# Six input slots in half-unit transfers, and the end of the statistics chain on GpSimd

## What was changed

CHUNKS goes from 3 to 2, so a transfer carries six jobs of a unit and not four; the layout of x and out in memory follows it, and each partition's run in a transfer grows from 7168 to 10752 bytes. There are six x slots, and three t buffers in place of four. SyncE issues, for each half unit, its store and then a load of the unit five ahead; that load waits for a store of one unit earlier. VectorE keeps the reciprocal and gives up the four operations behind it. ScalarE writes -mean and -0.5 (variance + eps) from PSUM to SBUF, ahead of the square root. GpSimd computes the Newton step (four operations) and the shift (one) from these, behind the addition of pair 3. The places of the first chain, of the statistics and of the reciprocal between the gates move, and those of the averages on TensorE move one pair earlier.

```diff
--- before.py
+++ after.py
@@ -29,15 +29,15 @@
 JOBS = STRIPS * GROUP_CH
 JOB = UNIT_IMAGES * PATCHES
 PAIRS = JOBS // 2
-CHUNKS = 3
+CHUNKS = 2
 CHUNK_JOBS = JOBS // CHUNKS
 CHUNK_PAIRS = CHUNK_JOBS // 2
 RUN = 512 // UNIT_IMAGES
 
-X_SLOTS = 5
+X_SLOTS = 6
 G_SLOTS = 2
 W_SLOTS = 2
-T_SLOTS = 4
+T_SLOTS = 3
 FIRST_IMAGES = 8
 PSUM_PAIRS = 3
 OWN, LEFT, RIGHT = range(3)
@@ -74,11 +74,16 @@
         bias = sb("bias", [P, 1])
         bias_plus_one = sb("bias_plus_one", [P, 1])
         eps = sb("eps", [P, 1])
+        minus_half_eps = sb("minus_half_eps", [P, 1])
 
         moments = sb("moments", [P, 2, UNIT_IMAGES, 2, BN // 2])
         offset = sb("offset", [P, UNIT_IMAGES, 2])
         square_sum = sb("square_sum", [P, UNIT_IMAGES])
         std = sb("std", [P, UNIT_IMAGES])
+        minus_half_var = sb("minus_half_var", [P, UNIT_IMAGES])
+        neg_mean = sb("neg_mean", [P, UNIT_IMAGES])
+        newton_a = sb("newton_a", [P, UNIT_IMAGES])
+        newton_b = sb("newton_b", [P, UNIT_IMAGES])
         rstd_raw = sb("rstd_raw", [P, UNIT_IMAGES])
         rstd = sb("rstd", [P, 2, UNIT_IMAGES])
         shift = sb("shift", [P, 2, UNIT_IMAGES])
@@ -89,7 +94,6 @@
         mean_ps, var_ps = averages[:, 0, 0:UNIT_IMAGES], averages[:, 1, 0:UNIT_IMAGES]
         scratch = ctx.enter_context(nc.psum_tensor("scratch", [P, 4, 128], fp32))
         offset_ps = scratch[:, 0, 0:2 * UNIT_IMAGES].rearrange("p (b e) -> p b e", e=2)
-        newton_a, newton_b = scratch[:, 1, 0:UNIT_IMAGES], scratch[:, 2, 0:UNIT_IMAGES]
 
         x_loaded = [[sem(f"x_loaded{s}_{c}") for c in range(CHUNKS)] for s in range(X_SLOTS)]
         x_stored = [[sem(f"x_stored{s}_{c}") for c in range(CHUNKS)] for s in range(X_SLOTS)]
@@ -105,6 +109,8 @@
         std_ready = sem("std_ready")
         coefficients_ready = sem("coefficients_ready")
         dve_step = sem("dve_step")
+        rstd_raw_ready = sem("rstd_raw_ready")
+        pool_step = sem("pool_step")
         g_ready = sem("g_ready")
         g_first_ready = sem("g_first_ready")
         half_convolved = sem("half_convolved")
@@ -153,22 +159,12 @@
                     load_taps(1)
             for u in range(UNITS):
                 ahead = u + X_SLOTS - 1
-                more = u >= 1 and ahead < UNITS
-                if u >= 1:
-                    store(u - 1, 1)
-                if more:
-                    load(ahead, 0)
-                if u >= 1:
-                    store(u - 1, 2)
-                if more:
-                    load(ahead, 1)
-                if u % 2 == 1 and u // 2 + 2 < GROUPS:
+                for c in range(CHUNKS):
+                    store(u, c)
+                    if u >= 1 and ahead < UNITS:
+                        load(ahead, c)
+                if u % 2 == 0 and u // 2 + 2 < GROUPS:
                     load_taps(u // 2 + 2)
-                store(u, 0)
-                if more:
-                    load(ahead, 2)
-            store(UNITS - 1, 1)
-            store(UNITS - 1, 2)
             for slot in range(X_SLOTS):
                 visits = (UNITS - slot + X_SLOTS - 1) // X_SLOTS
                 for c in range(CHUNKS):
@@ -190,6 +186,11 @@
 
             def root(u):
                 act.wait_ge(var_ready, u + 1)
+                if u >= 1:
+                    act.wait_ge(coefficients_ready, u)
+                nc.scalar.activation(neg_mean[:], mean_ps, ACT.Copy, scale=-1.0)
+                nc.scalar.activation(minus_half_var[:], var_ps, ACT.Identity,
+                                     scale=-0.5, bias=minus_half_eps[:, 0:1])
                 nc.scalar.activation(std[:], var_ps, ACT.Sqrt, bias=eps[:, 0:1]).then_inc(std_ready, 1)
 
             def normalize(u):
@@ -218,7 +219,7 @@
 
         @block.vector
         def _(dve):
-            STEPS = 6
+            STEPS = 2
 
             def statistics(u, images):
                 slot = u % X_SLOTS
@@ -255,27 +256,9 @@
 
             def invert_root(u):
                 dve.wait_ge(std_ready, u + 1)
-                nc.vector.reciprocal(rstd_raw[:], std[:]).then_inc(dve_step, 1)
-
-            def newton_product(u):
-                step_done(u, 3)
-                nc.vector.scalar_tensor_tensor(newton_a, var_ps, EPS, rstd_raw[:],
-                                               ALU.add, ALU.mult).then_inc(dve_step, 1)
-
-            def newton_correction(u):
-                step_done(u, 4)
-                nc.vector.scalar_tensor_tensor(newton_b, newton_a, -0.5, rstd_raw[:],
-                                               ALU.mult, ALU.mult).then_inc(dve_step, 1)
-
-            def correct_rstd(u):
-                step_done(u, 5)
-                nc.vector.scalar_tensor_tensor(rstd[:, u % 2], newton_b, 1.5, rstd_raw[:],
-                                               ALU.add, ALU.mult).then_inc(dve_step, 1)
-
-            def find_shift(u):
-                step_done(u, 6)
-                nc.vector.scalar_tensor_tensor(shift[:, u % 2], mean_ps, -1.0, rstd[:, u % 2],
-                                               ALU.mult, ALU.mult).then_inc(coefficients_ready, 1)
+                if u >= 1:
+                    dve.wait_ge(coefficients_ready, u)
+                nc.vector.reciprocal(rstd_raw[:], std[:]).then_inc(rstd_raw_ready, 1)
 
             def gate(u, p):
                 pair = u * PAIRS + p
@@ -293,6 +276,7 @@
             nc.vector.memset(edges, 0.0).then_inc(cleared, 1)
             gaps = weights[:].rearrange("p a v c k -> p (a v c) k")
             nc.vector.memset(gaps, 0.0).then_inc(cleared, 1)
+            nc.vector.memset(minus_half_eps[:], -0.5 * EPS)
             nc.vector.memset(eps[:], EPS).then_inc(cleared, 1)
             dve.wait_ge(constants_loaded, 64)
             nc.vector.tensor_scalar(bias_plus_one[:], bias[:], 1.0, None, ALU.add)
@@ -303,23 +287,16 @@
                 square_offsets(u)
                 sum_squares(u)
 
-            def second_chain(u):
-                invert_root(u)
-                newton_product(u)
-                newton_correction(u)
-                correct_rstd(u)
-                find_shift(u)
-
             statistics(0, range(UNIT_IMAGES))
             statistics(1, range(0, 3))
             first_chain(0)
             statistics(1, range(3, 7))
-            second_chain(0)
+            invert_root(0)
             statistics(1, range(7, UNIT_IMAGES))
             statistics(2, range(0, 3))
             first_chain(1)
             statistics(2, range(3, 7))
-            second_chain(1)
+            invert_root(1)
             statistics(2, range(7, UNIT_IMAGES))
 
             for u in range(UNITS):
@@ -328,24 +305,22 @@
                 if far < UNITS:
                     statistics(far, range(0, 3))
                 gate(u, 1)
-                if far < UNITS:
-                    statistics(far, range(3, 6))
-                gate(u, 2)
                 if near < UNITS:
                     first_chain(near)
                 if far < UNITS:
-                    statistics(far, range(6, 8))
+                    statistics(far, range(3, 5))
+                gate(u, 2)
+                if far < UNITS:
+                    statistics(far, range(5, 9))
                 gate(u, 3)
                 if far < UNITS:
-                    statistics(far, range(8, 11))
+                    statistics(far, range(9, 12))
+                if near < UNITS:
+                    invert_root(near)
                 gate(u, 4)
                 if far < UNITS:
-                    statistics(far, range(11, 14))
-                if near < UNITS:
-                    second_chain(near)
+                    statistics(far, range(12, 16))
                 gate(u, 5)
-                if far < UNITS:
-                    statistics(far, range(14, 16))
 
         @block.tensor
         def _(pe):
@@ -451,24 +426,44 @@
                     average_squares(u, half)
             for u in range(UNITS):
                 for p in range(PAIRS):
-                    if u + 2 < UNITS and p == 3:
+                    if u + 2 < UNITS and p == 2:
                         average_means(u + 2, 0)
-                    if u + 2 < UNITS and p == 5:
+                    if u + 2 < UNITS and p == 4:
                         average_squares(u + 2, 0)
                     convolve(u * PAIRS + p)
-                    if u + 2 < UNITS and p == 3:
+                    if u + 2 < UNITS and p == 2:
                         average_means(u + 2, 1)
-                    if u + 2 < UNITS and p == 5:
+                    if u + 2 < UNITS and p == 4:
                         average_squares(u + 2, 1)
             convolve(UNITS * PAIRS)
 
         @block.gpsimd
         def _(pool):
+            POOL_STEPS = 4
+
+            def step_done(u, n):
+                pool.wait_ge(pool_step, u * POOL_STEPS + n)
+
+            def coefficients(u):
+                pool.wait_ge(rstd_raw_ready, u + 1)
```

(15 more changed lines are left out.)

## The program it belongs to

```python
def _L0_conv_ref(x, kernel, alpha, bias):
    ch = x.shape[-1]
    rhs = kernel[:, :, None, :]
    conv = lax.conv_general_dilated(x, rhs, window_strides=(1, 1), padding='SAME', dimension_numbers=('NHWC', 'HWIO', 'NHWC'), feature_group_count=ch)
    gate = conv * alpha[0, 0] + bias[0, 0]
    return gate * x + x

def _gn(v, G=32, eps=1e-5):
    B_, H_, W_, C_ = v.shape
    g = v.reshape(B_, H_, W_, G, C_ // G)
    m = jnp.mean(g, axis=(1, 2, 4), keepdims=True)
    s = jnp.var(g, axis=(1, 2, 4), keepdims=True)
    return ((g - m) / jnp.sqrt(s + eps)).reshape(v.shape)

x = x + _L0_conv_ref(_gn(x), L0_conv_kernel, L0_conv_alpha, L0_conv_bias)
```

## Baseline

| what | value |
|---|---|
| median of 3 runs | 1003.38 us (993.36 to 1007.71) |
| the profiled execution, its own time | 998.62 us |
| its span in the profile | 996.8 us |
| TensorE matmul busy | 942.9 us (95%) |
| VectorE busy | 931.1 us (93%) |
| GpSimd busy | 808.8 us (81%) |
| ScalarE busy | 655.3 us (66%) |
| moved by DMA | 362.73 MB, mean 364 GB/s |

### One profiled run, no edit

The page is one execution under the profiler, slowest core; times in us unless marked ns, Lnnn a source line. Parts: engine busy times, 40 slices in busy tenths (PEclk is TensorE's granted clock), DMA queues, the critical chain, the costliest instruction groups (busy, mean ns, idle before and its releaser), DMA issues.

```text
span 996.8 us, 32329 instructions
## 1 busy us (share of the span) xinstructions
PE 942.9 (95%) x13824; PEld 619.5 (62%) x13824; DVE 931.1 (93%) x1989; ACT 655.3 (66%) x1178; POOL 808.8 (81%) x396
## 2 busy tenths in 40 slices
PE   0899999999999999999999999999999999999996
PEld 0566655666656666665665665666666666666675
DVE  6899999999999999999999999999999999999963
ACT  2566775766776766775765776766776766676670
POOL 0488887888888888887888887888888888888887
PEclk9999999999999999999999999999999999999998
DMA  8699999999999999999999999999999999999754
GB/s 352 262 362 384 376 369 368 383 387 387 382 368 381 380 381 385 384 371 367 369 371 383 375 389 376 376 382 387 381 382 388 391 376 372 384 379 378 284 204 199
DMA packets 60623, 362.73 MB, mean 364 GB/s; under 512 B 7104, under 2 KB 11328, under 8 KB 60480
## 3 DMA queue, kind: packets, MB, share of 16 engines
q1 hardware_dynamic: 60480, 360.67, 94.4%
HBM read 184.49 MB, written 176.16 MB: 362 GB/s over the span
## 4 chain that ended last, share of the span: by engine, by line
DVE 54%; DMA 27%; issue 8%; PE 5%; POOL 5%; SPq 0%; POOLq 0%; DVEq 0%
DVE moments L229 25%; DVE t L285 23%; DMA x<-x_in 16%; DMA out<-x 11%; POOL x L478 5%; PE conv L387 5%; DVE moments L248 1%; DVE scratch L262 1%; DVE scratch L267 1%; DVE rstd L272 1%; DVE rstd_raw L258 1%; DVE scratch L240 1%; DVE offset L240 0%; PE averages L354 0%; DVE square_sum L253 0%
## 5 line engine op out<-in xcount | busy, mean ns | idle before, releaser
L387 PE MATMUL conv<-g,weights 64*64 64x448 f32 (+1 forms) x12288 | 937.9, 450 | 13.2 <-DVE t L285 9.1
L478 POOL TENSOR_TENSOR x<-x,t 128x896 f32<-128x896 f32 x384 | 803.6, 2100 | 160.2 <-DVE t L285 159.5
L387 PEld LDWEIGHTS conv<-g,weights 64*64 64x64 f32 x12288 | 587.0, 133 | 308.7 <-issue 183.6
L200 ACT ACTIVATE g<-x,shift,rstd 128x336 f32<-128x336 f32 x1016 | 577.1, 662 | 221.5 <-DVE t L285 218.6
L229 DVE BATCH_NORM_STATS2 moments<-x 128x6 f32<-128x336 f32 x1024 | 453.5, 496 | 16.5 <-DMA x<-x_in 16.3
L285 DVE SCALAR_TENSOR_TENSOR t<-conv,bias_plus_one,g 128x896 f32<-128x896 f32 x384 | 436.7, 1137 | 21.2 <-PE conv L387 20.8
L354 PEld LDWEIGHTS averages<-moments,matrices 64*64 64x64 f32 x1024 | 50.0, 136 | 36.1 <-issue 18.8
L193 ACT ACTIVATE std<-averages,eps 128x16 f32<-128x16 f32 x64 | 17.5, 273 | 82.7 <-PE averages L354 82.7
L354 PE MATMUL averages<-moments,matrices 64*64 64x16 f32 x1024 | 46.2, 204 | 24.5 <-DVE moments L229 24.3
L187 ACT ACTIVATE weights<-taps,tap_scale 128x504 f32<-128x504 f32 x96 | 61.4, 704 | 0.0
L354 PEld LDWEIGHTS averages<-square_sum,matrices 64*64 64x64 f32 x512 | 32.3, 134 | 24.4 <-DVE square_sum L253 18.6
(11 more groups left out here) (11 smaller groups left out, 7.2 us busy)
## 6 DMA issues: line engine op xcount, KB each, us to landing
x<-x_in SPq DMA_DIRECT2D x192, 896.0 KB, 7.7
out<-x SPq DMA_DIRECT2D x192, 896.0 KB, 7.1
taps<-taps_in SPq DMA_DIRECT2D x32, 252.0 KB, 8.0
matrices<-matrices_in SPq DMA_DIRECT2D x1, 64.0 KB, 7.6
masks<-masks_in SPq DMA_DIRECT2D x1, 1.5 KB, 7.1
alpha<-alpha_in SPq DMA_DIRECT2D x1, 0.5 KB, 7.7
bias<-bias_in SPq DMA_DIRECT2D x1, 0.5 KB, 7.8
```

What stands on the lines that cost most here:

```text
L200: last = nc.scalar.activation(g[:, u % G_SLOTS, :, b, 1:1 + PATCHES], x[:, u % X_SLOTS, :, b, :], ACT.Identity, scale=rstd[:, u % 2, b:b + ...
L387: return nc.tensor.matmul(conv[pair % PSUM_PAIRS][into * HALF:(into + 1) * HALF, j, :, first:last], weights[inputs, u // UNITS_PER_GROUP % ...
L478: nc.gpsimd.tensor_tensor(xp, xp, tp, ALU.add).then_inc(pair_added, 1)
```

## Forecast, written ahead of the run

It took TensorE (14.6 to 14.7 us a unit) and the DMA as the limits left: 0.2 to 0.25 us in some 60 units saves 12 to 15 us, the last store returns 1 or 2; from 1003 us, 989 us, range 973 to 1004.

## Timing with the edit

Change in run time: -4.3%.

The kernel after takes 956.95 us (median, 955.87 to 958.07), the kernel before 999.69 us over the runs with it (993.36 to 1007.71). The ratio is 0.9569, with a 95% interval of 0.949 to 0.9647. The profiled execution took 958.07 us, its span is 956.2 us.

A forecast was written before the change was run, and what follows sets the result against it.

The forecast's parts named there:

- 980 us if the DMA could follow TensorE fully: Whole kernel: the forecast's faster case, 980 us in place of 989 us, if the DMA keeps up with TensorE.
- VectorE loses 0.75 us a unit: Repeated part: four operations behind the reciprocal leave VectorE, whose 14.7 us a unit falls to about 14.0 us.
- GpSimd just fits: Repeated part: GpSimd, at 12.6 us a unit, takes five operations of 0.2 to 0.3 us and ends near 14.0 us.
- The feared case: GpSimd's five operations cost 0.5 us each, it needs 15.2 us a unit, gates wait: 1015 us; slower by over 2%: 0.08.
- TensorE's floor of 14.6 us a unit: Repeated part: a unit's 192 convolution matmuls at 76 ns each, read from a stretch where nothing holds TensorE, bound it.
- the forecast 14.7 us: Repeated part: time of a unit after the change, set by TensorE's 14.6 to 14.7 us and the DMA.
- The DMA at its limit with a share of 0.99 at 382 GB/s: Repeated part: the DMA, already at share 0.99, would need 388 GB/s for a unit of 14.6 us.
- larger packets for one or two per cent: DMA transfers: packets half as long again and fewer transfers should give one or two per cent.
- The sixth slot ends the waits for loads: Repeated part: loads no longer wait for a store just issued, so VectorE's waits for loads, 1.34 us a unit, should go.
- The larger last store gives 1 or 2 us back: End of the kernel: the last store, larger by half, costs 1 or 2 us of the gain.
- 12 to 15 us less: Repeated part: the gain of 0.2 to 0.25 us in each of some 60 units, summed.

## Review

### Why the prediction was wrong

It forecast 989 us, with a range of 973 to 1004 us, and 980 us if the DMA could follow TensorE fully; the kernel took 956.95 us. That is 43 us less than the 999.69 us of before, where 14 us less were forecast. The direction and most of the mechanism were right. The limits of TensorE and of the DMA, which set the forecast, were not.

**The main cause.** The change took away two limits that stood close together, and let TensorE give the pace: a unit went from 14.88 to 14.17 us, and 63 units at 0.71 us less are the gain. One limit was VectorE's own work, 14.6 us a unit: that is the time of a unit with the new transfers alone, where the statistics wait for loads 0.3 us in the whole kernel. The other was the way in which loads and stores waited for each other, which added 0.3 us a unit on average. Without both a unit takes what TensorE takes, 14.2 us: it is busy for all of 200 us in the repeated part and makes up 89% of the chain of waits (the chain of work that ended last, followed back). The two parts were tried by themselves, beside a kernel before that took 1003.5 us there (the transfers are their number and order, the sixth slot, and three t buffers in place of four):

| | old transfers | new transfers |
|---|---|---|
| chain on VectorE, old places | 1003.5 us | 981.18 us |
| chain on GpSimd, new places | 1007.9 us | 956.95 us |

The last corner, 956.95 us, did not run beside the other three; the same kernel with thirds of a unit in place of halves did, and took 955.42 us. The three t buffers were not tried by themselves; in the kernel after VectorE's gates never wait for GpSimd's additions.

With the new transfers alone VectorE remained (78% of the chain of waits). With the chain on GpSimd alone the waits of the statistics for loads grew from 16.3 to 62.5 us and ate the whole gain. On top of the new transfers the same move gives its 24 us.

**VectorE loses 0.75 us a unit: right.** The prediction took the four operations between the reciprocal and the next gate off VectorE. The gate starts 0.15 us behind the reciprocal's start (505.51 and 505.66) where it was 1.00 us (513.85 and 514.85). The busy time fell from 931.1 to 889.2 us, 0.65 us a unit.

**GpSimd just fits: right.** The estimate of 0.2 to 0.3 us for each operation stands against 0.22 to 0.25 us, and five of them with the gaps between take 1.4 us (506.50 to 507.92). GpSimd is busy 190 of 200 us, 13.5 us a unit, and VectorE did not wait for it. The feared case of 0.5 us each and 1015 us did not come.

**TensorE's floor of 14.6 us a unit: the first step that failed.** The prediction divided 27.73 us of a tail piece of the chain by the 365 matmuls that the row names, 76 ns, and took 192 of them. But the count in a row of the chain is that of the pieces on the chain, not of all matmuls that ran in it: in the same 27.73 us the trace has 389, with the few that were under way at its edges. In that same tail of the kernel before the gates, with nothing else to wait for, start 2.30 us apart (920.03, 922.33, 924.63 us in the kernel after):

```profile
977.83 1.15 DVE L285 SCALAR_TENSOR_TENSOR t<-conv,bias_plus_one,g 128x896 f32<-128x896 f32 x1 [1.15 <-PE conv L387]
980.13 1.15 DVE L285 SCALAR_TENSOR_TENSOR t<-conv,bias_plus_one,g 128x896 f32<-128x896 f32 x1 [1.15 <-PE conv L387]
```

That is 13.8 us for six pairs, and a pair is 32 matmuls, 72 ns each. The 24 matmuls of averages in each unit, for which the floor had no term, add 0.4 us in the chain. So a unit comes to 14.2 us, and that is what the kernel after takes. The wrong count made the floor 0.8 us too long, and the missing averages hid half of it. The trace of before had the gates' times. The floor of 14.6 in place of 14.2 us is 0.4 of the 0.5 us between the forecast 14.7 us and the measured 14.17 us.

**The DMA at its limit with a share of 0.99 at 382 GB/s: the second step that failed.** The share went to 1.00 and the rate to 399 GB/s. So the share did not tell how much more there was, and the rate was what the kernel asked for: between 100 and 900 us no load of the kernel after waits for a store to land. The trace of before had already 420 GB/s while loads alone ran (stretch, its length, busy of TensorE, its weight loads, VectorE, ScalarE and GpSimd, clock, DMA share, GB/s), and 410 GB/s from 60 to 68 us:

```profile
20.00:35.00 15.00, 7.43 (x58) 4.49 (x58) 14.42 (x46) 7.84 (x15) 4.91 (x8) 1.00 1.02 420
```

The prediction looked to larger packets for one or two per cent, a term that no run shows; with transfers of a third of a unit, packets of 7168 in place of 10752 bytes, the kernel after took 955.42 us at the same 399 GB/s. The page "Perfetto Trace Analysis" of the Trainium skill, section Identifying the Most-Contended Engine, warns that the occupancy of the DMA engines misleads, and that TensorE's matmul busy time is no good measure while the busy share of its weight loads is one. This case's trace agrees with the first two: the DMA share is 0.99 and 1.00 at 382 and 399 GB/s, and matmul busy moved only from 95% to 96%. The busy share of the weight loads moved the right way, from 62% to 77%, but it is no measure of the rate here: with the old places TensorE did 0.4% fewer matmuls in 800 us, and the share was 70%. The page "DMA: Bandwidth & Descriptors" of the Trainium skill, section Specifications, puts the smallest transfer for full rate at 512 bytes; the pair of runs with 7168 and 10752 bytes agrees, as far as it goes.

**The sixth slot ends the waits for loads: right in the outcome, short in the reason.** It is the order of SyncE's list that counts, and the slot is what makes that order possible. In the old order a load waited for a store issued only a third of a unit before, and the next store stood behind it (294.3 us of such waits between 100 and 900 us). The sixth slot leaves that wait as it is, since in the old order the kernel then only loads one unit further ahead. With six slots and thirds but the old order the kernel took 1044.42 us, with the new order 955.42 us. With the new order and five slots it took 1554.26 us, since the loads then come too late in each unit and the statistics wait for them 498.4 us. Neither works alone. I had held, until the run, that the sixth slot would do by itself.

**The larger last store gives 1 or 2 us back: right and small.** From the start of the last gate to the end of the span it is 8.6 us (947.57 to 956.2) where it was 7.5 us (989.29 to 996.8).

**The sum.** From 1003 us, 12 to 15 us less and 1 or 2 us back are 989 to 993 us, so the forecast of 989 us stood at the edge of its own terms. The 980 us do not come out of them: 0.3 us (14.9 less 14.6) in 60 units are 18 us, and 1 or 2 us back make 986 or 987 us.

**The new places** had no term in the forecast. They are worth some 4 us with the chain on GpSimd (961.36 us with the old places, and 0.4% fewer matmuls in the same 800 us of the trace; the two kernels did not run beside each other), and with the Newton step still on VectorE they cost 29 us (1010.59 against 981.18 us), since more work then stands between two gates than the three PSUM buffers can cover. So they belong to the move of the chain.

What stays open: why a store in the old order with six slots takes 10.2 us to land (7.2 us in the kernel before, medians) although the rate is lower (348 against 382 GB/s), which may be what makes that kernel, at 1044.42 us, slower than the one with five slots at 1007.9 us; and how much of the 1554.26 us is the lower clock.

### What to carry to other kernels

Where two limits lie close together, as here (14.6 us a unit with the new transfers alone, 15.0 us with the chain on GpSimd alone), do not judge either change by its result alone: measure the pair. Set the forecast by the limit that is left. Read it from a stretch in which nothing else holds that engine, here the tail, and by how far apart the instructions start that take up its results; a count in a row of the chain is no count of what ran. In an issue list that runs in order, do not put a load that waits for a store issued just before it ahead of the next store. A further buffer pays when it lets each load wait for something long done. A full DMA share is no proof of a full DMA.

### What the runs showed of the hardware

- Near its top the share of the DMA engines hardly follows the rate: over 200 us it was 0.64 at 227 GB/s (new order, five slots), 0.97 at 348 (old order, six slots), 0.99 at 382 (before) and 1.00 at 399 (after). With the same bytes asked for at different times the landing of a store of 896 KB took, as a median from 400 to 710 us, 7.2 us (before), 7.5 us (new order, six slots, thirds) and 10.2 us (old order, six slots).
- Five small operations of GpSimd in a dependent row, 128 x 16 each, took 0.22 to 0.25 us each and started 0.30 to 0.34 us apart; VectorE's four behind its reciprocal took 0.17 to 0.18 us each and started 0.21 to 0.22 us apart.
- With five slots and the new order TensorE was busy 133.78 of 200 us, and its granted clock was 0.83 in that stretch, a mix of the levels 2.4 and 1.2 GHz (1.00 and 0.50), where it was 1.00 in the same stretch of the kernels before and after, which keep TensorE busy for 196 and 200 us of it. TensorE waited up to 9 us at a time for VectorE between 100 and 900 us. In one such wait it stood still from 509.5 to 517.1 us; the granted clock was 1.00 until 513 us, 0.90 from 513 to 514, 0.50 from 514 to 520, and 1.00 again from 521 us on.
